# A state-space scan layer: turning states back from PSUM instead of SBUF, and a depthwise accumulator in PSUM

## What was changed

- The scan of an odd unit writes its states over the exponentials in `dA` (PSUM), not over its `g` slot (SBUF).
- `turn_back` reads `dA` in place of `g`. So the exponential of unit i may only be written into that tile when the turn-back of unit i - 2 has ended: for odd i, k = 1 and k = 3 alike, the order on ScalarE is turn-back of i - 2, a wait for its end, exponential of i.
- GpSimd may refill an odd slot of `g` when the scan eight units before is done.
- Semaphore offsets change accordingly (`scanned` starts at 8 in place of 2), and a GpSimd memset of one slot before the loop goes.
- In `depthwise` the accumulator `acc` is a PSUM tile.

```diff
@@ PE
-                            pe.wait_ge(scanned, t * U + (i + 1 + 2))
+                            pe.wait_ge(scanned, t * U + (i + 1 + RING))
@@ ACT
             def turn_back(o, i):
-                act.activation(plain(back[:, o % HC]), turned(g[:, i % RING]), ACT.Identity).then_inc(turned_back, 1)
+                act.activation(plain(back[:, o % HC]), turned(dA[i % 2][:]), ACT.Identity).then_inc(turned_back, 1)
...
-                        act.wait_ge(scanned, t * U + (i + 1))
-                        if k == 1:
+                        act.wait_ge(scanned, t * U + (i - 1 + RING))
+                        if k % 2:
                             act.wait_ge(h_used, t * U + (i - 2 - 2 * HC + 1 + USED))
                             turn_back((i - 2) // 2, i - 2)
+                            act.wait_ge(turned_back, t * (U // 2) + (i // 2 + RING // 2))
                         act.activation(dA[i % 2][:], delta[:, s, k], ACT.Exp,
                                        scale=a_par[:, s, k * NS + n:k * NS + n + 1]).then_inc(exp_ready, 1)
-                        if k == 3:
-                            act.wait_ge(h_used, t * U + (i - 2 - 2 * HC + 1 + USED))
-                            turn_back((i - 2) // 2, i - 2)
@@ POOL
-            pool.memset(g[:, RING - 1], 0.0).then_inc(cleared, 1)
...
                             if k % 2:
-                                pool.wait_ge(turned_back, t * (U // 2) + (i // 2 + 1))
+                                pool.wait_ge(scanned, t * U + (i + 1))
@@ DVE
-                v.tensor_tensor_scan(y, x, y, 0.0, ALU.mult, ALU.add).then_inc(scanned, 1)
+                v.tensor_tensor_scan(x if k % 2 else y, x, y, 0.0, ALU.mult, ALU.add).then_inc(scanned, 1)
...
-            v.sem_inc(scanned, 2)
+            v.sem_inc(scanned, RING)
@@ depthwise
-        acc = a.sb("acc", [P, L])
...
+        acc = a.ps("acc", [P, L])
```

More of the change, by code:

```diff
@@ L504, in _ @@
             pe.wait_ge(const_loaded, 16)
-            pe.wait_ge(cleared, 6)
+            pe.wait_ge(cleared, 5)
             pe.wait_ge(c_loaded, 16 * NB)
@@ L667, in _ @@
                             make_a(1 - s, t * 2 + 2)
-            act.wait_ge(scanned, U * TILES + 2)
+            act.wait_ge(scanned, U * TILES + RING)
             act.wait_ge(h_used, U * TILES - 1 - 2 * HC + 1 + USED)
@@ L733, in _ @@
             v.memset(pick[:], 0.0).then_inc(cleared, 1)
-            v.sem_inc(scanned, 2)
+            v.sem_inc(scanned, RING)
             v.wait_ge(const_loaded, 16)
             v.tensor_scalar(minus[:], ident[:], -1.0, None, ALU.mult).then_inc(cleared, 1)
-            v.wait_ge(cleared, 5)
+            v.wait_ge(cleared, 4)
             v.memset(pick[0:1, :], 1.0).then_inc(cleared, 1)
@@ L742, in _ @@
             v.wait_ge(c_ready, NB)
-            v.wait_ge(cleared, 6)
+            v.wait_ge(cleared, 5)
             for b in range(NB):
```

## The program it belongs to

```python
# layer 0: four directions k of 1024 steps, 1536 channels, 16 states n per channel
xs = [x, x turned (columns first), x reversed, x turned and reversed]
delta = softplus(dts + dt_projs_bias)          # per direction and channel
def step(h, inp):
    dA = jnp.exp(dt[..., None] * A)            # A: one number per channel and state
    h = dA * h + (dt * ut)[..., None] * bt     # the recurrence
    y = jnp.sum(h * ct, axis=-1)
y = out_y[0] + flip(out_y[2]) + turn(out_y[1]) + turn(flip(out_y[3]))
# layer 2
y = conv(x, filt, groups=768)                  # 49 taps per channel
```

## Where the time went without the edit

| | |
|---|---|
| time, median of 3 (lowest to highest) | 8485.96 us (8483.08 to 8486.02) |
| profiled execution: time, span | 8485.1 us, 8483.3 us |
| TensorE matmul busy, share of span | 6659.6 us, 79% |
| VectorE | 5924.8 us, 70% |
| ScalarE | 5233.6 us, 62% |
| GpSimd | 4377.1 us, 52% |
| mean granted TensorE clock | 0.906 of full speed |

### Its profile

One profiled execution on the slowest core, in us unless ns is written; L12 is line 12 of the kernel. 1 busy time (PEld: TensorE's weight loads), 2 busy tenths in 40 slices (PEclk: granted clock), 3 DMA queues, 4 the chain that ended last, 5 costly groups with the idle time before them and its releaser, 6 DMA issues. The chain is left out here.

```text
span 8483.3 us, 82342 instructions
## 1 busy us (share of the span) xinstructions
PE 6659.6 (79%) x27762; PEld 3999.5 (47%) x27762; DVE 5924.8 (70%) x4670; ACT 5233.6 (62%) x4759; POOL 4377.1 (52%) x1819
## 2 busy tenths in 40 slices
PE   8987777777777777777777777999788866499999
PEld 3434555555555555555555553444344322245554
DVE  5436888888888888888888884311797599602552
ACT  1127889998888999888889983101686133102551
POOL 0007888888888888888888882100000266300000
PEclk9988888888889888988888888999899887799999
DMA  2111111111111111111111113012211000022112
GB/s 80 69 66 45 50 55 57 55 53 52 57 50 55 58 54 54 54 55 53 56 54 55 55 50 142 34 36 37 42 31 54 4 0 0 18 75 67 45 45 71
DMA packets 192730, 432.94 MB, mean 51 GB/s; under 512 B 70635, under 2 KB 75243, under 8 KB 192188
## 3 DMA queue, kind: packets, MB, share of 16 engines
q1 hardware_dynamic: 192396, 428.64, 15.5%
HBM read 341.15 MB, written 87.43 MB: 51 GB/s over the span
## 5 line engine op out<-in xcount | busy, mean ns | idle before, releaser
L703 POOL TENSOR_TENSOR scan_g<-scan_b_row,scan_dtu 128x1024 f32<-128x1024 f32 x1536 | 3612.5, 2380 | 575.4 <-PE scan_states L474 494.6
L714 DVE TENSOR_TENSOR_SCAN scan_g<-scan_dA,scan_g 128x1024 f32<-128x1024 f32 x1536 | 3463.5, 2280 | 636.6 <-ACT scan_dA L634 619.2
L634 ACT ACTIVATE scan_dA<-scan_delta,scan_a_par 128x1024 f32<-128x1024 f32 x1536 | 1681.7, 1112 | 165.3 <-DVE scan_g L714 164.0
L596 ACT ACTIVATE scan_back<-scan_g 128x1024 f32<-128x1024 f32 x769 | 1543.7, 2007 | 149.8 <-DVE scan_g L714 148.1
L474 PE MATMUL scan_states<-scan_ident,scan_back 128*128 128x128 f32 x6144 | 999.3, 315 | 581.4 <-ACT scan_back L596 580.9
L474 PE MATMUL scan_states<-scan_ident,scan_g 128*128 128x128 f32 x6144 | 965.4, 309 | 577.5 <-DVE scan_prod L720 577.2
L474 PEld LDWEIGHTS scan_states<-scan_ident,scan_back 128*128 128x128 f32 x6144 | 823.5, 163 | 892.4 <-ACT scan_back L596 803.2
L474 PEld LDWEIGHTS scan_states<-scan_ident,scan_g 128*128 128x128 f32 x6144 | 820.7, 161 | 824.3 <-issue 824.3
L1503 DVE TENSOR_REDUCE att_top<-att_ps_s 128x1 f32<-128x1024 f32 x320 | 390.8, 1221 | 245.6 <-PE att_ps_s L1404 211.9
L1854 DVE SCALAR_TENSOR_TENSOR dw_acc<-dw_pad,dw_cur,dw_acc 128x1024 f32<-128x1024 f32 x240 | 556.2, 2318 | 8.4
L1830 PE MATMUL dw_ps<-dw_pad,dw_diag 128*128 128x512 f32 x816 | 382.7, 631 | 185.3 <-ACT dw_diag L1770 104.8
(11 more groups left out here) (196 smaller groups left out, 8279.0 us busy)
## 6 DMA issues: line engine op xcount, KB each, us to landing
scan_b_row<-xdbl_dram SPq DMA_DIRECT2D x384, 512.0 KB, 3.6
scan_xc<-xc_dram SPq DMA_DIRECT2D x25, 512.0 KB, 3.1
y_dram<-scan_yt SPq DMA_DIRECT2D x25, 512.0 KB, 5.4
z_dram<-pin_zt SPq DMA_DIRECT2D x24, 512.0 KB, 2.7
xc_dram<-pin_xc SPq DMA_DIRECT2D x24, 512.0 KB, 4.0
out_y<-y_dram SPq DMA_DIRECT2D x4, 3072.0 KB, 11.1
out_z<-z_dram SPq DMA_DIRECT2D x4, 3072.0 KB, 12.3
proj_o<-o SPq DMA_DIRECT2D x8, 1536.0 KB, 6.7
```

Of the source, the lines that this page charges most:

```text
L596: act.activation(plain(back[:, o % HC]), turned(g[:, i % RING]), ACT.Identity).then_inc(turned_back, 1)
L634: act.activation(dA[i % 2][:], delta[:, s, k], ACT.Exp, scale=a_par[:, s, k * NS + n:k * NS + n + 1]).then_inc(exp_ready, 1)
L703: pool.tensor_tensor(turned(unit) if k % 2 else plain(unit), plain(b_row[:, n % 2]), plain(dtu[:, k]), ALU.mult).then_inc(g_ready, 1)
L714: v.tensor_tensor_scan(y, x, y, 0.0, ALU.mult, ALU.add).then_inc(scanned, 1)
```

## Forecast, written ahead of the run

It took the scan to be bound by a chain through VectorE, ScalarE and GpSimd, and depthwise by VectorE and GpSimd taking turns on SBUF. 8485 - 344 (scan) - 244 (depthwise) = 7897, rounded to 7900; range 7780 to 8160.

## Measured

Run time went down by 5.9%.

| | before | after |
|---|---|---|
| time, median (lowest to highest) | 8485.99 us (8483.08 to 8487.21) | 7984.98 us (7977.43 to 7991.32) |
| ratio, 95% interval | | 0.941, 0.9393 to 0.9426 |
| profiled execution: time, span | 8485.1 us, 8483.3 us | 7977.43 us, 7975.6 us |
| VectorE, ScalarE, GpSimd busy | 5924.8, 5233.6, 4377.1 us | 5728.6, 4589.3, 4239.1 us |
| mean granted TensorE clock | 0.906 | 0.923 |

Predicted were 7900 us with a range of 7780 to 8160. The time is inside, 85 us above the number. Where it lies is read in the order of the prediction, the scan's groups first. View: groups of instructions of the kernel after, shapes apart (columns as in the earlier trace rows, to which these answer; L1813 answers to the earlier trace rows).

What follows compares the result with a forecast made beforehand.

Steps and rivals of the forecast that it cites:

- Turn-back from PSUM: Scan: ScalarE's turn-back reading PSUM takes 1.02 us, bounds 1.00 and 2.0, against 2007 ns from SBUF.
- The rival that turned order costs as from SBUF: Scan: turn-backs from PSUM still take 2.0 us; total about 8493, no change; chance 0.04.
- Path per group: Scan: k=3 scan end to k=1 scan start shrinks 0.93 us; a quiet group of four units goes from 11.10 to 10.17.
- Order at k = 3: Scan: turn-back before the k=3 exponential is hidden in quiet groups, costs 0.45 us per raw-step group, 1.38 per logarithm group.
- the rival of a late TensorE: Scan: slower flips delay raw steps and sums, 6 us per tile, 144 in all, about 8040; chance 0.16.
- Odd scans into PSUM: Scan: 768 scans overwriting the bank they read cost nothing extra; bounds nothing and 0.91 us each.
- The slower rival: Scan and depthwise: VectorE's in-place PSUM instructions cost 0.91 us more each, total 8814; chance 0.08.
- 0.6 for the three short instructions of the skip diagonal: Scan: the skip diagonal's three short instructions add 0.6 us per tile, the longest 0.29.
- the next bound: Scan: GpSimd, busy 160 us per tile, stays under the new tile's length and becomes late nowhere.
- Depthwise: Depthwise stage: with the accumulator in PSUM, all multiply-adds go at 1.32 us; 373 us instead of 617, 244 less.
- the first tap: Depthwise: the one-operand multiply, 0.75 us before, writes PSUM and takes 1.22; bounds 0.75 and 1.28.
- The rival that the engines still take turns: Depthwise: VectorE and GpSimd still alternate for a reason other than operands, total 8141; chance 0.06.

Runs made afterwards that it cites:

- e3: Kernel before with the turn-back, still read from SBUF, put ahead of the exponential for k = 3 too, not waiting for its end: 8794.64 us.
- e5: e4 with the raw step one unit later, behind the k = 3 exponentials, and decay, plus and the first sum moved: 7861.64 us.
- e6: Kernel before, accumulator in SBUF, with GpSimd's depthwise adds after the first of each batch left out: 8248.6 us.
- e4: Kernel after with the copy of the last C row made by a reduction and the skip diagonal's scaled identity made by ScalarE: 7899.49 us.

## Looking back

### Why the prediction came out as it did

- **Turn-back from PSUM**: put at 1.02 us, measured 1021 ns. The rival that turned order costs as from SBUF is out.
- **Path per group**: 10.17 predicted, 10.12 measured. The guessed wait of 0.03 is 0.04; of the stall 0.16 is left, not 0.3 (the working's own numbers give 1.14 - 0.93 = 0.21).
- **Order at k = 3**: groups with the logarithm 11.55 predicted, 11.37 measured. Groups with the raw step 10.62 predicted, 10.48 in the median, but 10.86 in the mean: 16 of 96 last 11.6 to 13.05. That is the rival of a late TensorE in small, 32 us (what the 16 last beyond 10.48) of the 144 that it priced. Of the 96 groups these 16, and no others, have their step matmuls at a granted clock below 1.00. The same count for e3 and e5 (times in us, the matmuls from the first start to the last end):

| kernel | granted clock during the four step matmuls | groups | the four take | the group lasts |
|---|---|---|---|---|
| after | 1.00 | 80 | 1.88 | 10.47 to 11.15 |
| after | 0.50 to 0.69 | 16 | 2.72 to 3.62 | 11.61 to 13.05 |
| e3 | 1.00 | 42 | 1.88 | 12.31 to 12.37 |
| e3 | 0.50 to 0.71 | 54 | 2.66 to 3.62 | 13.43 to 14.94 |
| e5 | 1.00 | 73 | 1.88 | 10.10 to 10.36 |
| e5 | 0.50 to 0.72 | 23 | 2.63 to 3.62 | 10.10 to 10.36 |

  In e5, where the raw step stands one exponential later, the same slow matmuls lengthen no group. In one of the 16 (tile 16, counted from 0) ScalarE waits 3.21 us for the step matmuls, while at the same place of tile 8 it waits 0.64. View: ScalarE and then TensorE in order of time, kernel after.

```profile
2103.41 1.11 ACT L581 ACTIVATE scan_t_u<-scan_ysum,scan_bd 128x1024 f32<-128x1024 f32 x1 [0.64 <-PE scan_ysum L468]
...
3498.47 1.11 ACT L581 ACTIVATE scan_t_u<-scan_ysum,scan_bd 128x1024 f32<-128x1024 f32 x1 [3.21 <-PE scan_ysum L468]
```

```profile
2100.56 1.09 PE L475 MATMUL scan_states<-scan_ident,scan_back 128*128 128x128 f32 x8 [1.20 <-ACT scan_back L597]
2101.49 1.88 PE L468 MATMUL scan_ysum<-scan_xd,scan_wdt 80*128 80x512 f32 x4
...
3493.05 1.97 PE L475 MATMUL scan_states<-scan_ident,scan_back 128*128 128x128 f32 x8 [2.57 <-ACT scan_back L597]
3494.81 3.62 PE L468 MATMUL scan_ysum<-scan_xd,scan_wdt 80*128 80x512 f32 x4
```

  In tile 16 the four take 3.62 us instead of 1.88, the eight flips ahead of them 1.97 instead of 1.09: 2.62 more together, where the waits differ by 2.57. View: busy times by stretch, kernel after (columns as in the earlier trace rows; the first two stretches are the flips and step matmuls of tile 16 and of tile 8, the third is most of the scan).

```profile
3492.50:3498.40 5.90, 5.35 (x13) 3.13 (x14) 5.74 (x4) 2.73 (x3) 5.90 (x4) 0.50 0.24 89
2100.50:2103.40 2.90, 2.81 (x12) 1.50 (x12) 2.74 (x2) 2.25 (x3) 2.90 (x2) 1.00 0.01 3
...
697.00:4690.00 3993.00, 3055.17 (x16975) 2298.56 (x16974) 3755.12 (x1904) 3186.61 (x3017) 3662.39 (x1559) 0.90 0.17 58
```

  The granted clock is 0.50 during the late step, the lower of its two levels (1.2 of 2.4 GHz), and 1.00 in tile 8. Ahead of the flips TensorE had stood idle 2.57 us, in tile 8 1.20. Why the clock fell in one and not in the other is not shown. The flips of 1.97 that the prediction took for those after an idle stretch had a granted clock of 0.50 as well.
- **Odd scans into PSUM**: nothing predicted, next to nothing measured: 2291 ns, 11 more than the mean of all scans before (2280), 8 us in all. The slower rival (one bank, a read or a write) is out. The prediction also weighed VectorE's larger fixed cost for a PSUM source in the Trainium skill, "VectorE: DVE Perf Modes" (section on the TRN2 errata), at 66 us (an estimate from that page) on 1008 instructions. But the 768 scans read `dA` in PSUM before as well, so by the same estimate only the 240 multiply-adds would pay, 16 us. The trace doesn't agree with that either: multiply-adds on PSUM take 1290 ns in the median, on SBUF 1285 (L312 above, the same instruction in an earlier stage, and e6): 5 ns, not 65.
- **The step that failed: "0.6 for the three short instructions of the skip diagonal".** The term was mis-sized: it took their durations from before, and they cost 3.22 us per tile, 24 x (3.22 - 0.6) = 63 us of the 83 by which the scan's 4177 missed 4094. What hid them before was idle time of GpSimd. The working even called GpSimd the next bound (busy 3662 of 3993 us now, 92%, where it was 86%, not the 87 that the working starts from) but looked only for who waits for its results, not for whom it holds up. The rows had a sign of it: the filter copy L1839, 128x49 values, took 2340 ns beside GpSimd's adds, and with those adds gone it takes 184 in the median (e6). e4 shows the cause, as the group's excess goes with the two instructions, and e3 shows the same multiply at 2293 ns with the turn-back still in SBUF.
- The other 20 us of the scan: late raw steps (per tile 43.44 - 4 x 10.62 = 0.96 over) and the groups at a tile's ends (n = 0, 14, 15: 31.53 - 3 x 10.17 = 1.02 over), less 0.94 that the quiet groups and logarithms gained: about 25 us by the table's means. In the prediction's total some 110 us of terms put too low met some 25 put too high (quiet groups, logarithms, depthwise), so that a part of its closeness is luck.
- **Depthwise**: 373 predicted, 370.7 measured. Multiply-adds at 1290 ns and GpSimd's adds at 2363, neither doubled; the first tap came out at its upper bound, 1.28. The rival that the engines still take turns is out.

What stays open: how much of the 1.24 us by which the groups with a logarithm exceed the quiet ones (4 x 1.24 x 24 = 119 us) is due to its two table loads of 1.28 us each; at which unit each of TensorE's steps would fit; and what lowers TensorE's clock at some raw steps.

### What to carry over

Where two engines take turns on SBUF, moving one operand of one of them to PSUM can be worth much of a stage (617 to 371 us here), and a strided read can be far cheaper there (2007 to 1021 ns); price both from rows of the same kernel. When a change takes idle time out of a ring of engines, list the short instructions that used to lie in another engine's idle time, because their old durations need not hold once that engine is busy; look for a form of them that isn't held up. A step moved to close one gap is worth its gain only as long as the engine that feeds it isn't late itself.

### What the runs showed of the hardware that was not expected

- A VectorE copy of 128x8 went from 146 to 1162 ns and a 128x128 multiply from 287 to 2278 when GpSimd was busy, to the end of GpSimd's instruction each, while the reduction between them took 144 (151 before).
- VectorE overwrites in PSUM the very operand that it reads at its usual pace, in scans (2291 against 2280 ns) and multiply-adds (1290 against 1285), while a one-operand multiply that takes 0.75 us into SBUF takes 1280 ns into PSUM.
- The same four matmuls took 1.88 us at a granted clock of 1.00 and 3.62 at 0.50 within one stage: below 1.00 were 16 of 96 in the kernel after and 54 of 96 in e3, whose scan is slower.
